# A four-layer graph network on one core: the second pair sweep recomputes a step's difference and magnitude two steps earlier

**Trace summary.** The page is one execution under the profiler, slowest core; times in us unless marked ns, Lnnn a source line. Parts: engine busy times, 40 slices in busy tenths (PEclk is TensorE's granted clock), DMA queues, the critical chain, the costliest instruction groups (busy, mean ns, idle before and its releaser), DMA issues.

```text
span 2547.9 us, 51307 instructions
## 1 busy us (share of the span) xinstructions
PE 2041.4 (80%) x15325; PEld 921.8 (36%) x15336; DVE 2352.7 (92%) x3881; ACT 2265.3 (89%) x2868; POOL 1581.9 (62%) x1450
## 2 busy tenths in 40 slices
PE   3787786777777777777777777768999989989778
PEld 3666665222222222222222222223444444444378
DVE  5999998899999999999999999988998989989767
ACT  2889997899999999999999999968888888888678
POOL 4566776999999999999999999901011100111155
PEclk8999999899999999999999999989999999999989
DMA  3011100544444444444444444489998989989541
GB/s 106 24 36 31 31 29 16 205 173 182 181 179 179 178 180 181 181 181 179 179 179 188 179 179 179 181 309 333 332 332 308 326 326 324 332 311 333 208 132 48
DMA packets 160648, 488.36 MB, mean 192 GB/s; under 512 B 19008, under 2 KB 44672, under 8 KB 160448
## 3 DMA queue, kind: packets, MB, share of 16 engines
q1 hardware_dynamic: 153296, 474.02, 50.0%
q0 software_dynamic: 4688, 12.83, 1.4%
q10 hardware_dynamic: 2592, 0.66, 0.1%
HBM read 252.32 MB, written 235.13 MB: 191 GB/s over the span
## 4 chain that ended last, share of the span: by engine, by line
ACT 36%; issue 22%; PE 17%; DVE 11%; DMA 10%; POOL 2%; ACTq 1%; DVEq 1%; SPq 0%
ACT YG L777 14%; ACT ARENA L766 13%; PE PSUM L1093 6%; PE PSUM L1036 5%; DMA STATS<-skew 4%; DVE ARENA L1244 4%; DMA skew<-HT 4%; ACT YG L766 3%; ACT ARENA L789 2%; DMA MN<-masks 2%; DVE SM L1401 1%; ACT YG L805 1%; ACT SM L828 1%; PE PSUM L1165 1%; PE PSUM L1174 1%
## 5 line engine op out<-in xcount | busy, mean ns | idle before, releaser
L614 POOL TENSOR_TENSOR ARENA<-HT 128x2048 f32<-128x2048 f32 x256 | 921.4, 3626 | 52.8 <-PE PSUM L1052 52.3
L1052 PE MATMUL PSUM<-ARENA,W1T 128*64 128x512 f32 x3072 | 724.9, 603 | 212.8 <-ACT YG L777 205.0
L766 ACT ACTIVATE ARENA<-ARENA 128x2048 f32<-128x2048 f32 x384 | 885.6, 2575 | 6.4 <-POOL ARENA L614 6.4
L1401 DVE BATCH_NORM_STATS2 SM<-PSUM 128x6 f32<-128x512 f32 x1024 | 645.5, 685 | 15.5 <-PE PSUM L1052 11.0
L777 ACT ACTIVATE YG<-PSUM 128x1024 f32<-128x1024 f32 x320 | 539.1, 1685 | 1.9 <-DMA kept<-YG 1.8
L1052 PEld LDWEIGHTS PSUM<-ARENA,W1T 128*64 128x64 f32 x3072 | 190.8, 136 | 741.0 <-issue 628.7
L1388 DVE TENSOR_TENSOR ARENA<-HT,PSUM 128x2048 f32<-128x2048 f32 x128 | 291.0, 2274 | 0.0
L1052 PE MATMUL PSUM<-YG,W1T 128*64 128x512 f32 x1024 | 245.6, 600 | 53.7 <-ACT YG L777 53.7
L636 POOL DMA_DIRECT2D skew<-HT x32 | 17.8, 557 | 425.6 <-ACT HT L837 425.6
L766 ACT ACTIVATE YG<-YG 128x2048 f32<-128x2048 f32 x128 | 281.0, 2583 | 0.0
L614 POOL TENSOR_TENSOR YG<-HT 128x2048 f32<-128x2048 f32 x64 | 231.7, 3620 | 0.0
(11 more groups left out here) (253 smaller groups left out, 4013.2 us busy)
## 6 DMA issues: line engine op xcount, KB each, us to landing
kept<-YG SPq DMA_DIRECT2D x416, 512.0 KB, 2.7
MN<-kept SPq DMA_DIRECT2D x224, 512.0 KB, 5.7
ARENA<-kept SPq DMA_DIRECT2D x192, 512.0 KB, 5.8
ARENA<-in_adj_dram SPq DMA_DIRECT2D x32, 256.0 KB, 2.7
STATS<-skew POOLq DMA_DIRECT2D x32, 256.0 KB, 6.1
resid<-YG SPq DMA_DIRECT2D x32, 128.0 KB, 1.7
masks<-MN SPq DMA_DIRECT2D x1, 4096.0 KB, 11.2
H<-masks SPq DMA_DIRECT2D x32, 128.0 KB, 4.7
```

The source lines that it names most:

```text
L614: pool.tensor_tensor(pairs(PD[k % RING]), ahead(b, k), here(b, k), ALU.subtract).then_inc(diff_pool, 1)
L766: act.activation(PD[k % RING], PD[k % RING], ACT.Abs).then_inc(abs_a, 1)
L1052: ins = pe.matmul(lane(phase, k)[half * MID:(half + 1) * MID, c * 512:(c + 1) * 512], W1T[:, :], split[:, 2 * c:2 * c + 2, half, :], start ...
L1401: ins = dve.bn_stats(BNS[:, k * 12 + i * 6:k * 12 + i * 6 + 6], lane(phase, k)[:, i * 512:(i + 1) * 512])
```

**Starting point.**

| what | value |
|---|---|
| median time of 3 runs | 2553.98 us (2550.31 to 2555.29) |
| the profiled execution: time, span | 2549.67 us, 2547.9 us |
| first and last recomputed product of the second sweep start at | 1686.3 and 2397.4 us |
| 1730 to 2290 us (560 us): PE busy | 508.33 us |
| the same stretch: DVE busy | 502.30 us |
| the same stretch: ACT busy | 466.26 us |
| the same stretch: granted clock of PE, DMA share | 0.99, 0.91 |
| 1900 to 2200 us: the load queue waits for PE's score matmuls (L490 on L1093) | 190.7 us |

**Computes.**

```python
def _L2_gnn_ref(x, A_init, W1, b1, g1, be1, W2, b2, Wg, bg, gg, beg, Wt, bt):
    D = jnp.abs(x[:, :, None, :] - x[:, None, :, :])
    h = jnp.einsum('bijc,oc->bijo', D, W1) + b1
    m = jnp.mean(h, axis=(0, 1, 2))
    v = jnp.mean((h - m) ** 2, axis=(0, 1, 2))
    h = (h - m) / jnp.sqrt(v + EPS) * g1 + be1
    h = _leaky(h)
    s = jnp.einsum('bijo,uo->biju', h, W2)[..., 0] + b2[0]
    s = jnp.where(A_init > 0, s, NEG)
    A = jax.nn.softmax(s, axis=-1)
    y = jnp.einsum('bij,bjc->bic', A, x)
    ...
```

**Patch.** The leads of the difference and of the magnitude grow by two steps each. PE's product (lead 5), the affine (3) and the leaky (2) keep theirs. In steps of the loop: the three differences on DVE move from steps 3, 9 and 14 to 1, 7 and 12, and the three magnitudes on ACT from 12, 1 and 6 to 10, 15 and 4 (for recomputed steps 3, 8 and 13). No instruction is added or removed.

```diff
-DIFF_LEAD, ABS_LEAD, PAIR_LEAD, AFFINE_LEAD, LEAKY_LEAD = 10, 7, 5, 3, 2
+DIFF_LEAD, ABS_LEAD, PAIR_LEAD, AFFINE_LEAD, LEAKY_LEAD = 12, 9, 5, 3, 2
```

**Estimate beforehand.** PE and DVE were taken to share the second sweep's limit, each busy about nine tenths. A loss of 1.0 to 2.0 us for each of 32 graphs, 32 to 64 us, taken as 46, gave 2600 us, range 2572 to 2622.

**After the run.** Slower: a run takes 1.4% more time than it did.

The changed kernel takes 2589.97 us (median of 4 runs, 2588.44 to 2592.3) against 2553.49 us of the kernel before on the same chip: ratio 1.0145, 95% interval 1.0127 to 1.0163. That is 36.5 us slower, 1.14 us for each of the 32 graphs. The profiled execution's span went from 2547.9 to 2586.6 us, by 38.7 us. The recomputed products of the second sweep now run from 1684.8 to 2435.0 us instead of 1686.3 to 2397.4 us, 39.1 us longer, so all of the difference lies in that sweep. It isn't the clock: the granted clock of PE from 1730 to 2290 us was 1.00 after, against 0.99 before.

A forecast was written before the change was run, and what follows sets the result against it.

The forecast's parts named there:

- The differences ahead of the leakies: On DVE, differences of 2.28 us go ahead of the leakies of stored steps 9 and 14, with 1.67 and 0.21 us slack.
- The gain at step 8: On PE, step 8's product loses its 1.92 us wait for its magnitude; this doesn't pay back the delay before step 14.
- the magnitude of step 13: On ACT, it goes ahead of step 8's affine, which so starts hardly before its 2009.52; DVE's next leaky comes no sooner.
- the third difference: On DVE, it delays the softmax's normalisation, which PE's transposes need right behind the next step 3's product; no separate size.
- the later normalisation: The softmax's normalisation, delayed by the third difference, was to hold up PE's transposes; no separate size given.
- The sum: Net cost in the second sweep: 1.0 to 2.0 us more for each of 32 graphs, 32 to 64 us, taken as 46.
- About 2 us: PE stands about 2 us before step 14, and the product behind it, for the next step 3, with it.
- The strongest way to the other side: DVE reaches its leakies early enough in most graphs, PE keeps most of 55.4 us, near 2515 us; chance of faster 0.10.

**Why the prediction was right.**

The cause of the 36.5 us is one loop of work per graph through DVE, ACT and PE that became longer: from one graph's scores of step 14 to the next ones it takes 23.80 us after the change and took 22.56 us before, on average over 27 graphs. The earlier differences lengthen the stretch from DVE's leaky of step 8 to PE's scores of step 14 by 1.4 us (10.77 to 12.15 us), since DVE's list holds one 2.28 us difference more in it. Earlier in the loop, from step 3's affine to step 8's leaky, the removed wait for the magnitude could pay for this: with the moves of steps 3 and 8 alone that stretch fell from 8.53 to 6.99 us. But the earlier difference and magnitude of step 13 take the gain back (8.40 us). In PE's waits the change shows so: PE hardly waits for a magnitude any more (55.4 us fell to 9.3 us), but it waits 75.1 us for the leakies of stored steps 9 and 14, behind which DVE used to take the differences, and 21.6 us more for the softmax's normalisation.

- **The differences ahead of the leakies.** The forecast said that a 2.28 us difference now stands ahead of each of two leakies that had 1.67 and 0.21 us of slack. That is right: with the differences alone earlier the kernel took 2593.5 us, and with the two leakies then moved back ahead of them 2552.7 us, against 2553.8 us before. In a traced graph, from DVE's leaky of step 8 to PE's scores of step 14 it took 12.20 us with the differences ahead and 10.31 us with the leakies ahead.
- **The gain at step 8 isn't kept.** The forecast said that the magnitude of step 13, now ahead of the affine of step 8, and the third difference eat it. For step 13 as a whole that is right, and it decides the sign: with step 13 put back and steps 3 and 8 still early, the kernel took 2548.3 us, 5.4 us faster than before, though PE still waited 50.8 us for the two leakies. In a traced graph it was 6.45 us there from ACT's table load to step 8's affine, 8.48 us in the changed kernel and 8.43 us before. Step 13's difference and its magnitude were moved only together, so the part of each isn't shown. That the later normalisation costs is not shown either: PE waits 21.6 us more for it, but it stands again behind it, before step 9, for a leaky that comes in DVE's own order.
- **Neither half explains it alone.** Steps 3 and 8 alone give -5.4 us, step 13 alone +12.3 us, both +36.5 us. The gain of one half was what paid for its own loss; the other half removes that gain. A wait total of PE doesn't show this: 50.8 us of waits for the leakies stood in a kernel that was faster than before, and 48.3 us in one that took 2593.5 us.
- **What was mis-sized.** The sum was put at 1.44 us a graph (46 us) and came to 1.14 us (36.5 us). About 2 us were forecast before step 14; the stretch up to it grew by 1.9 us in a graph in which the kernel before waited for nothing there, but by 1.4 us on average. A gain was left out: in that stretch the kernel before often waited for the gathered score rows from DRAM, and these waits fell from 14.4 to 1.5 us. PE's stand is also spread over both steps, 1.16 us before step 9 and 1.28 us before step 14 in the traced graph, as PE comes to step 9 earlier than it used to (6.6 us after the start of step 8's affine, 7.3 us before).
- **The strongest way to the other side**, PE keeping most of the 55.4 us because DVE would wait less for the affines and so be early enough at its leakies, didn't occur (9.3 of the 55.4 us are one wait at the start of the sweep and could not be won). DVE waited longer for the affines of steps 3 and 8, not less: the group of these leakies idled 112.3 us in front of ACT's affine after the change, 66.1 us before. A difference went from a stretch in which DVE idles, behind the leaky of step 14, into one in which it doesn't, from step 8's leaky to step 14's.

That DVE takes its list strictly in order is seen in the changed kernel: the affine of step 9 ended at 2029.36 us, and its leaky began at 2033.55 us, behind a difference that started at 2031.36 us. The Trainium skill, in "PSUM — Partial Sum Buffer", section "Engine vs sequencer instructions", says the same of ScalarE, VectorE and GpSimdE, whose queues it calls strict FIFO; the trace agrees, with these 4.2 us.

What stays open: which of the two differences, that of step 3 or of step 8, costs more wasn't tried, nor other leads for each step apart. The traces point to step 8's: it is the one that came into the stretch up to step 14's leaky, while step 3's stood in it before and only went ahead of step 9's.

**What to carry to other kernels.**

When engines run in order and share a tight loop, "earlier" for one operation means "later" for whatever it now stands ahead of: list, for each moved operation, what it overtakes on its engine, and compare its length with the slack of the overtaken one at its reader. Look also whether the engine idled where the operation stood and is busy where it goes. Move the stages of a chain with the ones that feed them (the magnitudes without their differences cost 137.6 us here, part of it perhaps by a granted clock of 0.95 instead of 0.99), and move one step's chain at a time: two of the three moved steps together were 5.4 us faster, and the third turned that into 36.5 us slower.

**What the runs showed of the hardware.**

A table load of ScalarE stands in front of step 3's affine in every second graph (14 loads in the sweep), and it starts only when the product that the affine reads is done, though ACT had idled 1.69 us before it in the kernel before and 2.01 us after the change. It takes 1.28 us, and the affine starts 1.30 us after the load does (2018.57 to 2019.87 us). The Trainium skill, in "ScalarE: Activation LUTs", section "What ACT_TABLE_LOAD costs", gives 1283 ns for the load, which agrees, and about 1380 ns of drain besides for every switch to another table set. These traces show no such stretch, neither behind the load nor, where ACT comes straight from other work, ahead of it: with the changed kernel's leakies of steps 9 and 14 one loop step sooner on DVE, the load starts 0.01 us after a magnitude ends (2033.06 us), and the affine 1.30 us later.

```profile
2031.14 1.92 ACT L789 ACTIVATE ARENA<-ARENA 128x2048 f32<-128x2048 f32 x1 [1.71 <-DVE ARENA L1491]
2033.07 1.28 ACT L796 ACT_TABLE_LOAD   x1
2034.37 1.21 ACT L796 ACTIVATE ARENA<-PSUM,PC 128x1024 f32<-128x1024 f32 x1
```

In the changed kernel most graphs with the load take 24.47 us from the scores of step 14 to the next ones, and most graphs without it 23.17 us. That is 1.30 us more, what the load and its start take, so it seems to stand on the loop of work; a kernel without these loads wasn't run.
